# Two of four Hadamard blocks in a feed-forward stage as plain float32 products

**Profiler page.** The page is one execution under the profiler, slowest core; times in us unless marked ns, Lnnn a source line. Parts: engine busy times, 40 slices in busy tenths (PEclk is TensorE's granted clock), DMA queues, the critical chain, the costliest instruction groups (busy, mean ns, idle before and its releaser), DMA issues. The chain is left out here.

```text
span 1958.2 us, 32258 instructions
## 1 busy us (share of the span) xinstructions
PE 1802.3 (92%) x10709; PEld 1541.0 (79%) x10722; DVE 1165.9 (60%) x3051; ACT 960.1 (49%) x2313; POOL 608.3 (31%) x533
## 2 busy tenths in 40 slices
PE   4999999999999999789996899999999999857886
PEld 2889899989899999768885778888888888745663
DVE  7344545454545454476662577777777777755885
ACT  3454545454545454453331455545455455426773
POOL 0232323232323232283000243443434334313431
PEclk9999999999999999989997899999999999978997
DMA  4302020202020202134442501011010110000000
GB/s 153 131 33 81 32 80 32 80 32 80 32 80 32 80 32 92 49 120 127 129 129 89 206 15 51 11 51 46 13 48 11 51 46 16 22 0 1 28 27 33
DMA packets 43857, 117.64 MB, mean 60 GB/s; under 512 B 5408, under 2 KB 7328, under 8 KB 42656
## 3 DMA queue, kind: packets, MB, share of 16 engines
q1 hardware_dynamic: 43808, 117.02, 17.5%
HBM read 77.15 MB, written 31.46 MB: 55 GB/s over the span
## 5 line engine op out<-in xcount | busy, mean ns | idle before, releaser
L1326 POOL TENSOR_TENSOR head_raw<-head_raw,x_rr 128x512 f32<-128x512 f32 x128 | 133.4, 1042 | 261.7 <-DVE x_rr L1424 261.7
L614 DVE CUSTOM_DVE_ANT_0 a_prob<-a_s,a_mask 128x128 f32<-128x128 f32 x256 | 59.1, 286 | 197.6 <-PE a_s L724 195.7
L1362 ACT ACTIVATE head_raw<-head_raw,x_nb 128x256 f32<-128x256 f32 x256 | 128.3, 502 | 85.6 <-DVE x_nb L1450 79.8
L57 PE MATMUL a_bank<-a_wv_hi,xT_hi 128*128 128x256 f32 x512 | 145.8, 285 | 0.0
L59 PE MATMUL a_bank<-a_wv_hi,xT_lo 128*128 128x256 f32 x512 | 143.5, 280 | 0.0
L58 PE MATMUL a_bank<-a_wv_lo,xT_hi 128*128 128x256 f32 x512 | 142.6, 278 | 0.0
L407 POOL TENSOR_TENSOR a_prob<-a_prob,a_rr 128x512 f32<-128x512 f32 x64 | 66.7, 1043 | 235.0 <-DVE a_rr L626 235.0
L492 ACT ACTIVATE a_e<-a_bank 128x256 f32<-128x256 f32 x128 | 49.1, 383 | 169.9 <-PE a_bank L59 169.9
L1579 PE MATMUL x_s<-x_lat,x_qr 128*128 128x256 f32 x512 | 113.0, 303 | 20.7 <-DMA x_qr<-x_rot_swap 15.1
L512 ACT ACTIVATE a_prob<-a_prob,a_nb 128x128 f32<-128x128 f32 x256 | 99.2, 389 | 59.0 <-DVE a_nb L619 59.0
L1445 DVE CUSTOM_DVE_ANT_0 head_raw<-x_s,t_mask 128x256 f32<-128x256 f32 x256 | 98.4, 422 | 38.8 <-PE x_s L59 36.6
(11 more groups left out here) (286 smaller groups left out, 5697.6 us busy)
## 6 DMA issues: line engine op xcount, KB each, us to landing
attT<-a_att SPq DMA_DIRECT2D x32, 512.0 KB, 2.7
head_raw<-attT SPq DMA_DIRECT2D x16, 1024.0 KB, 6.0
head_raw<-in_xw SPq DMA_DIRECT2D x8, 1024.0 KB, 7.1
x_qr<-x_rot_swap SPq DMA_DIRECT2D x128, 64.0 KB, 2.0
latents<-a_parts_of_seq SPq DMA_DIRECT2D x8, 768.0 KB, 5.0
x_lat<-latents SPq DMA_DIRECT2D x4, 1536.0 KB, 9.9
X<-in_x SPq DMA_DIRECT2D x4, 1024.0 KB, 8.9
raw_q<-in_wq SPq DMA_DIRECT2D x8, 512.0 KB, 5.9
```

The source lines that it names most:

```text
L57: pe.matmul(out, lh, rh, start=first, stop=False)
L614: ins = dve.tensor_tensor_reduce(prob[:, h, t, :], s_ps[h][:, t * P:(t + 1) * P], mask[:, :], 1.0, -3e38, ALU.add, ALU.max, mx[:, h, t:t + 1])
L1326: pool.tensor_tensor(prob[:, t], prob[:, t], rr[:, t, :].unsqueeze(2).to_broadcast([P, 2, KEYS]), ALU.mult).then_inc(p_ready, 1)
L1362: ins = act.activation(prob[:, t, h, :], prob[:, t, h, :], ACT.Exp, bias=nb[:, t, h:h + 1], scale=X_SCALE, accum_out=rs[:, t, h:h + 1])
```

**Old kernel.**

| | before |
|---|---|
| median of 3 runs | 1959.4 us (1957.47 to 1964.18) |
| profiled execution | 1959.95 us, span 1958.2 us |
| TensorE (PE) busy, share of span | 1802.3 us, 92% |
| VectorE (DVE) busy | 1165.9 us, 60% |
| ScalarE (ACT) busy | 960.1 us, 49% |
| GpSimd (POOL) busy | 608.3 us, 31% |
| mean granted TensorE clock | 0.972 |
| records of W's products (L2026), first and last start | 1789.9 and 1940.7 us |

**Task.**

```python
def fwht(x):                     # Walsh-Hadamard transform over the last dim
    ...
    return x * (1.0 / jnp.sqrt(n))

def hbitlinear(x, w, bits):
    xh = fwht(x)
    xq = act_quant(xh, bits)     # per-token absmax, rounded to 8 bits
    wq = weight_quant(w)         # ternary
    return jnp.einsum('bsh,oh->bso', xq, wq)

h = hbitlinear(hidden_states, w_up, 8)      # 512 -> 1024
h = jnp.square(jax.nn.relu(h))
out = hbitlinear(h, w_down, 8)              # transform over 1024, then 1024 -> 512
```

**Change tried.** Blocks 0 and 1 of v are no longer divided: ScalarE copies them to a plain float32 tile `whole`, and TensorE multiplies that with the matrix read as float32. VectorE's subtraction for those blocks (S) is gone. Blocks 2 and 3 keep the leading and the trailing part, and the tiles u have only those two blocks. W of a tile may start once `whole` is copied and GpSimd's trailing part is there.

```diff
--- before.py
+++ after.py
@@ -1672,7 +1672,8 @@
         rec = sb("rec", [P, 1])
         factor = sb("factor", [P, 1])
         sq, sums, v = (sb(n, [P, M, 512]) for n in ("sq", "sums", "v"))
-        u = [sb("u_" + n, [P, M, 512], F32R) for n in ("hi", "lo")]
+        whole = sb("whole", [P, 2, 512])
+        u = [sb("u_" + n, [P, 2, 512], F32R) for n in ("hi", "lo")]
         amax2 = sb("amax2", [P, 2])
         unit = sb("unit", [P, 1])
         gain = sb("gain", [P, 1])
@@ -1818,9 +1819,9 @@
                 pool.tensor_tensor(v[:, 2:4], sums[:, 0:2], sums[:, 2:4], ALU.subtract).then_inc(v_done[1], 1)
 
             def S(n):
-                pool.wait_ge(u_hi, 2 * n + 2)
+                pool.wait_ge(u_hi, n + 1)
                 alone(pool, lone["pool"])
-                pool.tensor_tensor(u[1][:, 2:4], v[:, 2:4], u[0][:, 2:4].bitcast(F32),
+                pool.tensor_tensor(u[1][:, :], v[:, 2:4], u[0][:, :].bitcast(F32),
                                    ALU.subtract).then_inc(u_ready[1], 1)
 
             over_windows(pool, nothing, nothing, nothing, nothing, U, V, S, nothing, nothing, nothing,
@@ -1866,10 +1867,10 @@
             def S(n):
                 if not is_at(n, 0):
                     act.wait_ge(w_done, 2 * GT * n)
-                for half in range(2):
-                    act.wait_ge(v_done[half], n + 1)
-                    act.activation(u[0][:, 2 * half:2 * half + 2], v[:, 2 * half:2 * half + 2],
-                                   ACT.Copy).then_inc(u_hi, 1)
+                act.wait_ge(v_done[0], n + 1)
+                act.activation(whole[:, :], v[:, 0:2], ACT.Copy).then_inc(u_ready[0], 1)
+                act.wait_ge(v_done[1], n + 1)
+                act.activation(u[0][:, :], v[:, 2:4], ACT.Copy).then_inc(u_hi, 1)
 
             def R2(s, i):
                 if not is_at(s, 0):
@@ -1926,11 +1927,6 @@
                 dve.wait_ge(sums_done[0], n + 1)
                 dve.wait_ge(sums_done[1], n + 1)
                 dve.tensor_tensor(v[:, 0:2], sums[:, 0:2], sums[:, 2:4], ALU.add).then_inc(v_done[0], 1)
-
-            def S(n):
-                dve.wait_ge(u_hi, 2 * n + 1)
-                dve.tensor_tensor(u[1][:, 0:2], v[:, 0:2], u[0][:, 0:2].bitcast(F32),
-                                  ALU.subtract).then_inc(u_ready[0], 1)
 
             def R1(s, i):
 
@@ -1972,7 +1968,7 @@
                                          scalar=back[:, i % 2:i % 2 + 1], in1=tile_of_X(s),
                                          op0=ALU.mult, op1=ALU.add).then_inc(result_ready, 1)
 
-            over_windows(dve, T, H1, H2, nothing, nothing, V, S, nothing, R1, R2, nothing, D2)
+            over_windows(dve, T, H1, H2, nothing, nothing, V, nothing, nothing, R1, R2, nothing, D2)
 
         @block.tensor
         def _(pe):
@@ -2020,12 +2016,16 @@
                 if not is_at(s, 0):
                     pe.wait_ge(y2_done, s)
                 for m in range(M):
+                    out_ps = w_ps[m // 2][:, m % 2 * 256:(m % 2 + 1) * 256]
                     for k in range(2):
-                        for part in range(2):
-                            at = k * 256 + i * P
-                            mm = pe.matmul(w_ps[m // 2][:, m % 2 * 256:(m % 2 + 1) * 256],
-                                           u[part][:, m, at:at + P], h3[:, k, 0:256],
-                                           start=(k == 0 and part == 0), stop=(k == 1 and part == 1))
+                        at = slice(k * 256 + i * P, k * 256 + i * P + P)
+                        if m < 2:
+                            mm = pe.matmul(out_ps, whole[:, m, at], h3[:, k, 0:256].bitcast(F32),
+                                           start=(k == 0), stop=(k == 1))
+                        else:
+                            for part in range(2):
+                                mm = pe.matmul(out_ps, u[part][:, m - 2, at], h3[:, k, 0:256],
+                                               start=(k == 0 and part == 0), stop=(k == 1 and part == 1))
                     if m % 2:
                         mm.then_inc(w_done, 1)
```

**Estimate beforehand.** The prediction took VectorE as the tighter engine, with TensorE the limit after the change: some 5 us saved over six full windows, 3 us lost at the end, so -2 us, giving 1957 us, range 1950 to 1965.

**Outcome.** The edit hardly moved the run time (+0.47%).

The changed kernel takes 1969.34 us (median of 11 runs, 1964.79 to 1975.76) where the kernel before takes 1960.04 us (11 runs on the same chips). The ratio is 1.0047, with a 95% interval of 1.0034 to 1.006: some 9 us slower, and outside the range of the prediction. The profiled execution took 1970.76 us, with a span of 1969.0 us.

A forecast was written before the change was run, and what follows sets the result against it.

The forecast's parts named there:

- Saving of VectorE: Each two-tile window: dropping VectorE's 3.08 us trailing part takes 1.4 us off its path; 0.8 us less per full window.
- next limit at 19.9 us: Settled windows: TensorE's 17.2 + 1.65 us plus an unhidden round trip to ScalarE becomes the limit near 19.9 us.
- Cost of TensorE: Products on v: four pairs per tile become plain float32 products, 0.94 to about 1.75 us; 1.65 us more per window.
- The 3 us that the prediction added for the last three tiles: End of the feed-forward: TensorE on the path at granted clock 0.74, longer products costing about 3 us.
- The way to the slower side: Longer products delay transposes and up-projection; 0.6 us more per window plus the tail's 3 us, about 1966 us; slower: chance 0.14.

**Why the prediction was wrong.**

**The main cause.** The prediction said about 2 us faster; the change made the kernel 9.3 us slower (1969.3 against 1960.0 us). The main cause is a collision that the change doesn't name: VectorE and GpSimd compute the two halves of v from the same sums at the same moment. Before, VectorE started 0.07 us ahead and took 1.23 us. After, in each of the three passes over two row tiles (windows) that a loop executes, GpSimd started ahead, by 0.28 us in the first and 0.06 us in the others, and VectorE's half took 3.2 to 3.4 us, on the path to the row maxima. That made each of these windows 2.1 to 2.3 us longer, 6.6 us in all, and a fall of TensorE's clock in one of them added 1.7 us. The feed-forward lost 9.2 us; most of the rest is the window ahead of the loop, 1.0 us longer, as it is in every kernel with the longer products (22.3 us against 21.4) and not with the subtraction removed alone (21.1). With one wait added that lets GpSimd start only behind VectorE, and all else of the change kept, the kernel took 1958.2 us; the kernel before took 1957.6 us with the same wait. With VectorE's subtraction removed and TensorE's work as before, it took 1970.0 us: the loss without any longer product.

**The step that failed.** The prediction added up terms for the subtraction and for the products, and left all of VectorE's other operations at the durations that they had. It asked which of VectorE and TensorE has more work in a window, and did not look at which of VectorE's operations run beside one of GpSimd's. The kernel before showed the sign twice: the subtraction took 3.08 us in the settled windows, where GpSimd had started its own 0.39 us earlier, and 1.23 us where VectorE was first; and the first v of the feed-forward took 3.14 us where all others took 1.23. With the subtraction went one such collision, and another came in its place. The page of the Trainium skill "SBUF — State Buffer", section "SBUF: two separate sides", says that VectorE and GpSimd share a pair of ports as an exclusive lock: of a GpSimd operation that reads SBUF and a VectorE operation with two SBUF inputs, the one that starts first has the pair for the whole instruction, and the other stands still. The traces agree: whichever of the two starts first keeps its own 1.23 or 2.40 us, and the other ends after it, at 3.4 us.

**Why VectorE came late.** With the subtraction shrunk to one element, 0.15 us long but still in its place, v started 0.11 us behind the sums again in the loop, took 1.23 us, and the kernel took 1959.5 us. So it isn't the freed time that turned the order around but the missing instruction (or its wait) in VectorE's stream: all kernels without it start v 0.23 us behind the sums in the loop, and 0.46 us in its first pass. Only the loop shows this; in the windows written out next to it v starts 0.1 us behind the sums with and without the subtraction. What in the fetching or issuing of a loop's instructions makes these 0.12 us and more was not tried and stays open.

**The clock.** In the changed kernel TensorE stood idle for 2.5 us before its products on v (W) behind each late v, and after one of the three the granted clock fell to 0.58 for 4.1 us, which cost 1.7 us (24.54 against 22.88 us). With the subtraction removed and the old products, that idle time was 3.3 us and the clock fell all three times; the two longest falls, some 7 and 10 us, made windows of 26.0 and 26.9 us instead of 23.0. With GpSimd held back the idle time was 0.3 to 0.5 us and no window of the loop fell. Two windows with 2.5 us of idle time kept 2.4 GHz, so that idle time makes the fall possible, not certain.

**Saving of VectorE: bounded by the wrong wait.** The prediction took VectorE for the tighter engine, let 1.4 us come off its path and gave 0.8 us less for each full window, TensorE being the next limit at 19.9 us. Without the collision the windows took 20.68 us (with GpSimd held back) and 20.56 us (with the subtraction shrunk), against 20.74 before: less than 0.2 us. What it left out is ScalarE. With the subtraction removed and the old products, VectorE's f_q rounding came 1.06 us earlier in a window at full clock, much as the prediction had it, but VectorE's sums came at 15.51 us in the window in both kernels, because they wait for ScalarE's squares, and ScalarE works without a gap over 0.1 us from the second scaling of w_ps to these squares, some 8.3 us. VectorE's and ScalarE's rows of work are tied there within 0.2 us, so taking work from one gives nothing more.

**Cost of TensorE: the work right, its effect not.** The prediction gave 1.65 us more TensorE work per window; its busy time rose from 17.2 to 18.8 us. In the window ahead of the loop the products cost 1.0 us. In the loop they never showed as a limit: with them, and no collision, its windows are no longer than before. With the whole subtraction kept they took 21.2 to 21.9 us at full clock, and the kernel 1964.6 us, but there VectorE's two f_q steps took 1.19 and 1.38 us instead of 0.69 and 0.43, each beside an operation of GpSimd: once more the order of these two engines. The 3 us that the prediction added for the last three tiles came and were hidden: from the end of the window behind the loop to the last scaling the changed kernel was 2.6 us longer, and the stretch from there to the last result 2.4 us shorter, at a granted clock of 0.81 instead of 0.56. With GpSimd held back the first of the two was only 0.7 us longer than before, so a part of the 2.6 us is the clock as well, and the share of the products in it is not separated.

**The way to the slower side** had nearly the right size, 1966 us, for another reason: it had the saving waited away by TensorE and 0.6 us more in each window, and the time with GpSimd held back (1958.2 us) shows that TensorE costs nothing on balance.

**What to carry to other kernels.**

Where VectorE and GpSimd split one step and are released by the same signal, hundredths of a microsecond can decide which of them pays, and an edit elsewhere in either stream can turn the order; make the order explicit with a wait, so that the engine off the path goes second. Read the durations of one operation over all its instances (least, median, greatest) before you sum: two values for one shape are the sign to look for a collision, and the sum needs to say who wins it after the change. And an operation removed from an engine gains only up to the next signal that its successors wait for; follow them through every engine, not just the two busiest.

**What the runs showed of the hardware.**

- VectorE's 128x1024 float32 operation with both inputs in SBUF took 1.23 us alone, and 3.07 to 3.43 us where GpSimd's of the same shape had started up to 0.4 us earlier; GpSimd's took 2.40 us alone and 3.4 us where VectorE had started 0.06 to 0.07 us earlier. In these pairs the first keeps its time. VectorE's f_q steps, with one input, also grew beside GpSimd's operations: the rounding from 0.69 to 1.19 us, the clipping from 0.43 to 1.38 us.
- Removing one instruction from VectorE's stream moved the start of another, several steps away, by 0.12 us in the loop and by 0.35 us in its first pass, and not at all in the same code written out next to the loop; a 0.15 us operation added in the gap between sums and v moved it by nothing in the loop.
- A kernel with less work in it than the one before took 10 us more (1970.0 against 1959.8 us).
